# An eight-core fused macaron block: the sums of the first rotated head pair move from GpSimd and VectorE to TensorE, with value products, weight pieces and zero matmuls moved

**Trace summary.** How to read it: one execution, slowest core, us unless ns; L and a number is a source line. 1 busy time by engine, 2 the same in 40 slices (tenths; PEclk the granted TensorE clock), 3 DMA queues, 4 the chain that set the end, 5 groups by cost and what they waited for, 6 DMA issues and landing times.

```text
span 180.2 us, 3132 instructions; the slowest of 8 cores (177.7 to 180.2 us)
## 1 busy us (share of the span) xinstructions
PE 160.3 (89%) x1045; PEld 135.3 (75%) x1045; DVE 114.7 (64%) x348; ACT 67.8 (38%) x150; POOL 83.9 (47%) x99
## 2 busy tenths in 40 slices
PE   7999959997847999199999988999978999999891
PEld 2467948765725898198899988999978999989561
DVE  1945585875866577055689686989666666844432
ACT  3072437177411645013234533344543243334011
POOL 5626623559881787350094965094974400000100
PEclk9999995799965589755799999999999999999999
DMA  4889994100049255784046258655259600000001
GB/s 126 207 235 273 272 330 192 30 0 2 4 107 216 48 139 115 176 187 108 0 120 139 45 116 196 141 131 131 61 115 208 145 4 0 0 4 0 2 0 30
DMA packets 11413, 19.61 MB, mean 109 GB/s; under 512 B 2187, under 2 KB 7542, under 8 KB 11269
## 3 DMA queue, kind: packets, MB, share of 16 engines
q1 hardware_dynamic: 11397, 19.41, 42.8%
HBM read 9.71 MB, written 1.89 MB: 64 GB/s over the span
## 4 chain that ended last, share of the span: by engine, by line
PE 53%; POOL 14%; DMA 12%; SPq 8%; issue 4%; DVE 4%; ACT 2%; POOLq 0%; ACTq 0%; DVEq 0%
PE PS L1298 16%; PE PS L1207 9%; DMA KS<-parts_k 6%; PE PS L1233 6%; PE PS L1260 6%; POOL parts_k L588 6%; DMA parts_k<-in_w 5%; PE PS L1315 5%; PE PS L1110 3%; POOL rt L580 3%; PE PS L1277 2%; POOL KS L563 1%; POOL rt L551 1%; SPq L430 1%; SPq L400 1%
## 5 line engine op out<-in xcount | busy, mean ns | idle before, releaser
L1298 PE MATMUL PS<-early,XN 128*128 128x264 f32 (+7 forms) x256 | 48.1, 324 | 0.0
L1298 PEld LDWEIGHTS PS<-early,XN 128*128 128x128 f32 x256 | 39.9, 200 | 2.6
L978 DVE TENSOR_TENSOR early<-PS,early 128x231 f32<-128x231 f32 (+6 forms) x112 | 32.8, 293 | 9.6 <-PE PS L1244 5.7
L1233 PE MATMUL PS<-QS,KS 128*128 128x264 f32 (+7 forms) x128 | 27.8, 323 | 7.8 <-DMA KS<-parts_k 7.7
L1233 PEld LDWEIGHTS PS<-QS,KS 128*128 128x128 f32 x128 | 21.4, 208 | 9.8 <-DMA KS<-parts_k 9.2
L761 ACT ACTIVATE early<-PS 128x496 f32<-128x496 f32 (+1 forms) x48 | 20.8, 501 | 14.5 <-PE PS L1260 14.2
L741 ACT ACTIVATE early<-PS 128x264 f32<-128x264 f32 x16 | 6.3, 391 | 49.8 <-PE PS L1244 49.8
L1207 PE MATMUL PS<-xs,ws 128*128 128x512 f32 x60 | 22.4, 506 | 0.2 <-DVE rt L931 0.2
L962 DVE SCALAR_TENSOR_TENSOR rt<-PS,b_all,rope_k 128x512 f32<-128x512 f32 x24 | 16.8, 745 | 6.7 <-PE PS L1207 6.6
L580 POOL TENSOR_TENSOR rt<-rt 128x512 f32<-128x512 f32 (+1 forms) x18 | 19.3, 1093 | 0.5 <-DVE rt L962 0.5
L1260 PE MATMUL PS<-QB,KB 67*128 67x264 f32 (+7 forms) x128 | 18.7, 291 | 0.6 <-DVE QB L993 0.4
(11 more groups left out here) (121 smaller groups left out, 233.3 us busy)
## 6 DMA issues: line engine op xcount, KB each, us to landing
KS<-parts_k SPq DMA_DIRECT2D x48, 128.0 KB, 2.4
rope_k<-in_rope_k SPq DMA_DIRECT2D x1, 2048.0 KB, 15.1
q_scratch<-parts_q SPq DMA_DIRECT2D x12, 132.0 KB, 2.3
QS<-q_scratch SPq DMA_DIRECT2D x6, 264.0 KB, 4.1
parts_k<-in_rope_kp SPq DMA_DIRECT2D x2, 512.0 KB, 8.6
KS<-parts_k SPq DMA_DIRECT2D x4, 256.0 KB, 4.3
QB<-q_scratch SPq DMA_DIRECT2D x3, 264.0 KB, 4.8
parts_k<-in_w SPq DMA_DIRECT2D x3, 256.0 KB, 9.9
```

What stands on the lines that cost most here:

```text
L978: dve.tensor_tensor(place, PS[:, bank_of(h, part), start:start + cols_of(b)], place, ALU.max).then_inc(max_steps, 1)
L1233: pe.matmul(bank[:, start:start + cols_of(b) + extra(b)], KS[:, slot, b * P:(b + 1) * P], QS[:, h % Q_RING, b * PITCH - extra(b):], start= ...
L1298: done = pe.matmul(PS[:, Y_BANK, b * PITCH:NQ], XN[:, b, :], PT[:, h % 2, col:col + cols_of(b)], start=(b == 0), stop=(b == PARTS[2][-1][0]))
```

**Timings so far.**

| | before |
|---|---|
| time, median of 3 runs | 183.19 us (182.27 to 192.22) |
| the profiled execution: time, span of its slowest core (core 3) | 182.02 us, 180.2 us |
| busy share: PE, PEld, DVE, ACT, POOL | 89%, 75%, 64%, 38%, 47% |
| granted TensorE clock, mean of core 3 | 0.905 |
| chain that ended last: PE, POOL, DMA, SyncE's queue | 53%, 14%, 12%, 8% |

**Reference program.**

```python
x = x + 0.5 * ffn(layernorm(x), W_r, W_k, W_v, mu_r, mu_k)
x = x + attn(layernorm(x), wq, bq, wk, bk, wv, bv, wo, bo)
x = x + 0.5 * ffn(layernorm(x), W_r, W_k, W_v, mu_r, mu_k)

def attn(x, ...):                      # x (2, 1024, 128), 16 heads of 64
    q = (x @ wq.T + bq).reshape(B, S, H, DK).transpose(0, 2, 1, 3)
    k = (x @ wk.T + bk).reshape(B, S, H, DK).transpose(0, 2, 1, 3)
    v = (x @ wv.T + bv).reshape(B, S, H, DK).transpose(0, 2, 1, 3)
    q, k = rope(q, k)                  # q * cos + rotate(q) * sin, the same for k
    scores = einsum('bhqd,bhkd->bhqk', q, k), causal mask
    out = einsum('bhqk,bhkd->bhqd', softmax(scores / sqrt(DK)), v)
    return merge_heads(out) @ wo.T + bo

def ffn(x, ...):                       # x_prev is x moved by one token
    r = sigmoid((mu_r * x + (1 - mu_r) * x_prev) @ W_r.T)
    k = relu((mu_k * x + (1 - mu_k) * x_prev) @ W_k.T) ** 2
    return r * (k @ W_v.T)
```

**Patch.** TensorE adds the two products of units 0, 1 and 2 by two matmuls with the identity into one PSUM bank (`add_rotated`); ScalarE rounds from there, and VectorE forms the rests that GpSimd formed before. GpSimd's list then begins with unit 3. The four groups of value products get four banks, so the third and fourth run ahead of the second transposition of the normalized tokens, and six zero matmuls stand behind that transposition. The weight pieces 2, 3 and 4 are rounded on ScalarE behind all token work and their rests formed on GpSimd ahead of unit 3. Of the 20 zero matmuls between units 2 and head 0's first scores 6 stay. ScalarE's round of unit 6 stands ahead of head 2's maximum, and TensorE's projection of unit 7 behind head 2's first scores instead of ahead of them. The banks of the first fills change to suit.

```diff
@@ -80,7 +80,9 @@
 ALL_UNITS = PAIR_UNITS + UNITS * (QUADS - 1)
-FIRST_BANKS = [3, MAX_BANK, PROJ_BANK, 4, Y_BANK, 3] + [PROJ_BANK, Y_BANK] * 5
+FIRST_BANKS = [3, MAX_BANK, PROJ_BANK, 4, Y_BANK, MAX_BANK] + [4, MAX_BANK] * 3 + [PROJ_BANK, Y_BANK] * 2
+SUM_BANKS = (3, PROJ_BANK, Y_BANK)
+VALUE_BANKS = (4, Y_BANK, 3, MAX_BANK)
@@ -119,8 +121,8 @@
     if n < PAIR_UNITS:
-        return 1 if n == 0 else n - 1
-    return PAIR_UNITS - 2 + 2 * (n - PAIR_UNITS) + half + 1
+        return n - UNITS + 1
+    return UNITS + 2 * (n - PAIR_UNITS) + half + 1
@@ -277,11 +279,10 @@
         part_rests_ready = sem("part_rests_ready")
-        quick_sums_ready = sem("quick_sums_ready")
+        summed = sem("summed")
         first_keys_ready = sem("first_keys_ready")
...
         first_key_rests_ready = sem("first_key_rests_ready")
-        quick_key_rest_ready = sem("quick_key_rest_ready")
         first_query_rests_ready = sem("first_query_rests_ready")
@@ -534,7 +535,8 @@
             pool.wait_ge(normalized, 6)
-            weight_rests(2)
+            for piece in range(PAIRS, W_PIECES):
+                weight_rests(piece)
@@ -555,22 +557,6 @@
                                    ALU.subtract).then_inc(part_rests_ready, 1)
-            def first_key_rest(k, n, count, done):
-                rows, others = head_rows(k), head_rows(1 - k)
-                pool.wait_ge(first_keys_ready, count)
-                pool.tensor_tensor(KS[others, k, chunk_cols(n)], unit_place(n)[rows, 0, :],
-                                   KS[rows, k, chunk_cols(n)].bitcast(F32), ALU.subtract).then_inc(first_key_rests_ready, 1)
-                pool.wait_ge(first_key_rests_ready, done)
-            def first_query_rest(k):
-                rows = head_rows(k)
-                pool.wait_ge(first_queries_ready, 2 * k + 2)
-                pool.tensor_tensor(QB[0:DK, k, :], unit_place(UNIT_Q["pair"])[rows, 0, :],
-                                   QS[rows, k, :].bitcast(F32), ALU.subtract).then_inc(first_query_rests_ready, 1)
-                pool.wait_ge(first_query_rests_ready, k + 1)
@@ -588,20 +574,9 @@
-            add_pair(0)
-            first_key_rest(0, 0, 1, 1)
-            first_query_rest(0)
-            add_pair(3)
-            pool.wait_ge(sums_ready, sums_done(3))
-            first_key_rest(1, 0, 3, 2)
-            first_query_rest(1)
-            first_key_rest(1, 2, 4, 3)
-            weight_rests(3)
-            subtract_pair(3)
-            for n in (4, 5):
+            for n in range(UNITS, PAIR_UNITS):
                 add_pair(n)
                 subtract_pair(n)
-            weight_rests(4)
             for n in range(PAIR_UNITS, PAIR_UNITS + UNITS):
@@ -660,7 +635,7 @@
                 act.activation(VO[:, QUAD * g:QUAD * (g + 1), 0:E],
-                               PS[:, 4 + g % 2, :].rearrange("p (h e) -> p h e", e=E), ACT.Copy).then_inc(vo_ready, 1)
+                               PS[:, VALUE_BANKS[g], :].rearrange("p (h e) -> p h e", e=E), ACT.Copy).then_inc(vo_ready, 1)
@@ -681,31 +656,29 @@
             relu_of_keys(2)
-            weight_heads(2)
             gates(2)
...
             value_outputs(1)
-            weight_heads(3)
             token_heads(0)
-            token_heads(1)
             value_outputs(2)
             value_outputs(3)
+            token_heads(1)
             token_heads(2)
             act.activation(warm[:, :], eps[0:1, 0:1], ACT.Exp)
+            for piece in range(PAIRS, W_PIECES):
+                weight_heads(piece)
...
-                if n == 0:
-                    act.wait_ge(sums_ready, sums_done(n))
-                else:
-                    act.wait_ge(quick_sums_ready, 2)
-                act.activation(KS[head_rows(k), k, chunk_cols(n)], unit_place(n)[head_rows(k), 0, :],
+                act.wait_ge(summed, n + 1)
+                act.activation(KS[head_rows(k), k, chunk_cols(n)], PS[head_rows(k), SUM_BANKS[n], :],
                                ACT.Copy).then_inc(first_keys_ready, 1)
...
             def first_queries(k):
-                act.wait_ge(quick_sums_ready, 1)
+                n = UNIT_Q["pair"]
+                act.wait_ge(summed, n + 1)
                 for half in range(2):
-                    act.activation(QS[head_rows(half), k, :], unit_place(UNIT_Q["pair"])[head_rows(k), 0, :],
+                    act.activation(QS[head_rows(half), k, :], PS[head_rows(k), SUM_BANKS[n], 0:NQ],
                                    ACT.Copy).then_inc(first_queries_ready, 1)
@@ -774,19 +747,18 @@
             begin_max(0)
+            round_pair(3)
             copy_keys(0)
-            weight_heads(4)
-            round_pair(3)
+            round_pair(4)
+            round_pair(5)
             copy_keys(1)
-            begin_max(1)
-            round_pair(4)
             for h in range(H):
...
                 if h == 0:
-                    round_pair(5)
+                    begin_max(1)
+                    round_unit(PAIR_UNITS)
                     begin_max(2)
                     copy_keys(2)
-                    round_unit(PAIR_UNITS)
                 elif h == 1:
@@ -921,10 +893,10 @@
-                        dve.wait_ge(first_key_rests_ready, 2)
+                        dve.wait_ge(summed, 1)
                     if n == 5:
-                        dve.wait_ge(first_query_rests_ready, 2)
+                        dve.wait_ge(summed, 2)
                 dve.wait_ge(filled, fill + 1)
@@ -932,18 +904,19 @@
-            def add_quickly(n):
-                place = unit_place(n)
-                dve.wait_ge(products_ready, products_of(2 * n + 2))
-                dve.tensor_tensor(place[:, 0, :], place[:, 0, :], place[:, 1, :], ALU.add).then_inc(quick_sums_ready, 1)
-            def first_key_rest_quickly():
-                rows, others = head_rows(0), head_rows(1)
-                dve.wait_ge(first_keys_ready, 2)
-                dve.tensor_tensor(KS[others, 0, chunk_cols(2)], unit_place(2)[rows, 0, :],
-                                  KS[rows, 0, chunk_cols(2)].bitcast(F32), ALU.subtract).then_inc(quick_key_rest_ready, 1)
+            def first_key_rest(k, n, count):
+                rows, others = head_rows(k), head_rows(1 - k)
+                dve.wait_ge(first_keys_ready, count)
+                dve.tensor_tensor(KS[others, k, chunk_cols(n)], PS[rows, SUM_BANKS[n], :],
+                                  KS[rows, k, chunk_cols(n)].bitcast(F32), ALU.subtract).then_inc(first_key_rests_ready, 1)
+            def first_query_rest(k):
+                rows = head_rows(k)
+                dve.wait_ge(first_queries_ready, 2 * k + 2)
+                dve.tensor_tensor(QB[0:DK, k, :], PS[rows, SUM_BANKS[UNIT_Q["pair"]], 0:NQ],
+                                  QS[rows, k, :].bitcast(F32), ALU.subtract).then_inc(first_query_rests_ready, 1)
@@ -951,9 +924,7 @@
                         dve.wait_ge(tables_loaded, 32)
-                        dve.wait_ge(first_key_rests_ready, 3)
-                        dve.wait_ge(quick_key_rest_ready, 1)
+                        dve.wait_ge(summed, 3)
                     dve.wait_ge(part_rests_ready, rests_done(n - 2))
@@ -1011,24 +982,26 @@
                     pair_products(n, half)
-            add_quickly(1)
-            add_quickly(2)
+            first_key_rest(0, 0, 1)
             for half in range(2):
                 pair_products(3, half)
-            first_key_rest_quickly()
-            for half in range(2):
-                pair_products(4, half)
+            first_key_rest(0, 2, 2)
+            for n in (4, 5):
+                for half in range(2):
+                    pair_products(n, half)
             dve.wait_ge(mask_loaded, 64)
...
                 maximum(0, part)
+            first_query_rest(0)
+            reduce_max(0)
+            first_key_rest(1, 0, 3)
+            shift_rows(0)
+            first_key_rest(1, 2, 4)
+            first_query_rest(1)
             for half in range(2):
-                pair_products(5, half)
-            reduce_max(0)
-            shift_rows(0)
+                products(PAIR_UNITS, half)
             maximum(1, 0)
             maximum(1, 1)
-            for half in range(2):
-                products(PAIR_UNITS, half)
             for h in range(H):
@@ -1138,14 +1111,24 @@
                     pe.wait_ge(value_weights_ready, 3)
-                if g >= 2:
-                    pe.wait_ge(vo_ready, g - 1)
+                elif g >= 2:
+                    pe.wait_ge(residual_updated, g)
                 for k in range(QUAD):
...
                     rows = slice(DK * half, DK * (half + 1))
-                    done = pe.matmul(PS[:, 4 + g % 2, k * E:(k + 1) * E], wvo[rows, 0, n, :], wvo[rows, 1, n, :],
+                    done = pe.matmul(PS[:, VALUE_BANKS[g], k * E:(k + 1) * E], wvo[rows, 0, n, :], wvo[rows, 1, n, :],
                                      start=True, stop=True)
                 done.then_inc(vo_summed, 1)
+            def add_rotated(n):
+                place = unit_place(n)
```

(49 more changed lines are left out.)

**Outcome.**

| | before | changed |
|---|---|---|
| time, median | 183.19 us (182.27 to 192.22) | 187.82 us (187.75 to 190.13) |
| the profiled execution: time, span of its slowest core | 182.02, 180.2 us | 187.88, 186.1 us |
| busy share: PE, PEld, DVE, ACT, POOL | 89, 75, 64, 38, 47% | 87, 74, 62, 37, 41% |
| granted TensorE clock, core 3 | 0.905 | 0.886 |

What follows compares the result with a forecast made beforehand. The stage was taken to end with head 2's first scores waiting for pair 1's keys, behind SyncE and GpSimd. Lighter GpSimd work and an earlier front, less adds and unit 7, gave 0.7 to 1.7 us off 182.6: 181.4 us, range 179.0 to 183.8.

Steps and rivals of the forecast that it cites:

- head 2's first scores start when their keys are there: At the stage's end: these scores, at 57.1 us, wait for pair 1's keys, whose arrival moves to 55.4 us.
- everything behind the last rests of heads 4 to 7 keeps its order: Behind quad 1's last rests at 70.43 us: those move up by 0.7 us, and all later work keeps its order.
- A term that was too small: unit 7: Its projection, 2.9 us at half clock, between head 2's first scores and head 1's second ones, takes back about a microsecond.
- The half clock: Strongest way to end slower: TensorE at half clock during the adds, which take 8.6 us; with unit 7, 186.9 us.
- Unit 0's projection: At the front: the first six matmuls, 2.91 us at half the clock, may get it full.
- The adds: On TensorE ahead of unit 3's last products: 1.7 us each for units 0 and 2, 0.9 for unit 1, 4.3 in all.
- Unit 3's products: Behind the adds on TensorE: put at 40.0 us, 1.2 later than before.
- the front: Value products leave the place between the token transpositions, so VectorE's token rest at 30.36 us comes about 1 us earlier.
- GpSimd's last query rest: In GpSimd's chain ahead of pair 1's keys: put at 47.1 us, 1.7 earlier than before.
- the keys' transfer: The DMA of pair 1's keys, 3.96 us from 53.14 before: arrival put at 55.4 us.
- 4 us of rests taken off GpSimd: In GpSimd's chain between 38.9 and 52 us: pair 0's rests go, besides some 2.5 us of weight pieces.

**Why the prediction was wrong.**

The forecast was 181.4 us, a gain of about a per cent, and the kernel took 187.8.

- **The main cause.** The change let heads 0 and 1 run one after the other. Before, TensorE ran head 1's first scores and unit 6's projection between the transposition of head 0's maximum and head 0's second scores, and VectorE took head 1's maxima ahead of unit 6's products. In the changed kernel pair 0's sums sit in PSUM banks 3, 5 and 7 until VectorE has formed their rests; bank 3 is also that of head 1's first scores, and head 1's key rests stand behind head 0's maximum in VectorE's list. So head 1's first scores were put behind head 0's second ones and moved from 45.6 to 50.4 us on core 3, and its maxima behind unit 6's products, from 47.9 to 54.7. With head 1's key rests formed ahead of unit 5's products, its first scores ahead of the transposition of head 0's maximum and its maxima ahead of unit 6's products (ScalarE's start of them moved to suit), all the rest of the change kept, the kernel took 183.74 us, 1.001 of the kernel before [0.996, 1.005], against 1.030 [1.020, 1.041].
- **The step that failed: head 2's first scores start when their keys are there.** The forecast took them to wait for their keys and for nothing else, as they did before (57.14 us, at the end of the DMA), and moved them up with the keys to 55.4 us; what the new order of heads 0 and 1 costs was in no term of its sum. The keys did come earlier, by 54.8 us. But in TensorE's list those scores stand behind the transposition of head 1's maximum, which on core 3 ran from 57.10 to 58.0 us, and behind a small matmul on its row maxima at 58.62; they began at 58.72. Taking the DMA away uncovered a second wait, and the change had made that wait longer. That everything behind the last rests of heads 4 to 7 keeps its order did hold: those rests start 4.3 us later (74.69 instead of 70.43), and so do the four matmuls at 97.30 (92.97 before).
- **A term that was too small: unit 7.** Its projection behind head 2's first scores was said to take back about a microsecond. From head 2's first scores to head 1's second ones it is 4.12 us in the changed kernel and 0.85 before, so 3.3 us (62.25 - 58.13 and 57.44 - 56.59, medians of the cores). Moved into TensorE's gap ahead of head 1's transposition it brought the kernel to 185.29 us, 1.016 of the kernel before [1.007, 1.026]; a higher clock behind it can be part of that.
- **The half clock.** The forecast held a fall to half clock during the adds to be the strongest way to a slower kernel, at 186.9 us. The time was near, the reason was not, and that is luck: during the adds the clock was full (1.00 from 28 to 38 us on core 3, 0.73 before). It was half by 45.9 us, at the end of 3.23 us in which TensorE had nothing to do. Ten zero matmuls in that gap held it to 54 us on half of the cores and took the kernel to 185.17 us, 1.012 of the kernel before [1.005, 1.020]. The Trainium skill, page "TensorE: Matmul & The Clock Gate", Part 1 (the HAM clock gate), says that a monitor halves the array's clock according to how busy it has lately been; the trace agrees, with 0.50 and 1.00 as the two levels. With the order of heads 0 and 1 put back as told above TensorE still stood 2.34 us at that place, and the time was regained while the clock was at 0.50 to 0.65 on every core from 46 to 54 us; from 54 us on it was higher than in the changed kernel (0.50 to 0.72 against 0.50 to 0.56 until 62 us). So a full clock there is not needed to get the time back, but how much of the loss went by way of the clock is open.
- **What was right, or better than said.** Unit 0's projection came 1.4 us earlier and at full clock (1.64 instead of 2.91 us). The adds took 2.61 and 1.72 us, 4.33 in all, against 4.3 estimated. Unit 3's products ended at 38.7 us, where 40.0 was said: the adds cost 2.6 us more than the zero matmuls that had stood there (1.74 us), and the front gained 2.7 us where 1.4 was assumed. GpSimd's last query rest ended at 44.6 us (47.1 said) and the keys' transfer by 54.8 (55.4 said). The forecast counted 4 us of rests taken off GpSimd between 38.9 and 52 us; there were three there, 3.3 us together.

By head 1's second scores the changed kernel was 4.8 us late (median of the cores): 1.5 us were there at head 2's first scores, 3.3 came with unit 7. That was passed on: head 2's second scores came 5.6 us later, and the kernel ended 4.6 us later. What stays open is why the kernel with both put right, the order of heads 0 and 1 and the place of unit 7, ends at 182.16 us, no clear gain over the kernel before (0.998 [0.993, 1.003]), though its front is faster and GpSimd has seven microseconds less to do; the clock is one candidate (0.50 to 0.69 from 46 to 54 us, 0.78 to 0.92 before), and a run with the zero matmuls added to both was not made.

**What to carry to other kernels.**

When a change shortens the wait that ends a stage, look up what stands ahead of the stage's first instruction in the same engine's list, and when that is done; the new end is the later of the two. A result that is moved into PSUM takes a bank until its last reader, so read off which later work wants that bank and where the reader stands in its own list. And look for the gaps that a new order opens on TensorE: the one of 3.2 us here, where 1.07 us had stood before, had no work and no zero matmuls in it, and filling it with ten took the ratio from 1.030 to 1.012.

**What the runs showed of the hardware.**

- The cores of one execution run the same list of instructions and still part, and with them their clocks. In the kernel before, they are 2.5 us apart at head 0's second scores (45.5 to 48.0 us) and 4.7 at head 2's (63.3 to 68.05); the last core's clock was 0.73 from 28 to 38 us and 0.50 from 54 to 62, core 0's 0.90 and 1.00. At the end their spans lie between 177.7 and 180.2 us, the last core being the same, and it sets the time.
- A gain can go as the clock falls: with only the value products and six zero matmuls moved as in the change, head 2's first scores came 1.7 us earlier than before, yet five cores had a clock of 0.50 to 0.54 from 54 to 62 us, one before, and head 2's second scores began where they had before (65.22 against 65.13 us). That the one made the other was not tested.
